# Dynamic products over 1024 pixels at once, x loaded ahead of the image transfers, a place for every row operation

## What was changed

One VectorE instruction now takes a tap's 1024 pixels out of two neighbouring PSUM banks (18 products instead of 36 an image); TensorE still writes 512 at a time and waits for a free pair of banks at the first of two. The next x is loaded at position `LOAD_AT`, instead of behind the projected image's transfers; as the statistics' group product writes to a bank that the offset tiles use too, TensorE waits for all eight tiles to be read. Each of a unit's 1 to 5 VectorE instructions has a position of its own. All tables have new numbers.

```diff
                 replicate(f, 3)
+                yield LOAD_AT
+                if f + 1 < batches:
+                    load_x(f + 1)
                 yield STEP["L3"] + 8
...
                         .then_inc(s_imgw[slot], 16)
-                if f + 1 < batches:
-                    load_x(f + 1)
...
             def first(f):
                 yield FIRST_AT[1]
+                wait(pe, s_oms, f * TILES)
                 group_stats(f * 2 + 1, 4, OM + TG // 8)
...
-                    if i >= 4:
-                        pe.wait_ge(s_wu, f * 2 * K * TAPS + i - 3)
+                    if i >= 4 and h == 0:
+                        pe.wait_ge(s_wu, f * K * TAPS + i // 2 - 1)
                     pe.matmul(bank(4 + i % 4), w2x[:, half, tap, :], tr[:, h * HALF:(h + 1) * HALF],
...
-                for i in range(K * TAPS * 2):
-                    half, tap, h = i // (2 * TAPS), i // 2 % TAPS, i % 2
-                    if i % 4 == 0:
-                        yield STEP["dyn"] + i // 4 + 1
+                for i in range(K * TAPS):
+                    half, tap = i // TAPS, i % TAPS
+                    if i % 2 == 0:
+                        yield STEP["dyn"] + i // 2 + 1
                     wait(ve, s_v, summed)
-                    ve.wait_ge(s_w, f * 2 * K * TAPS + i + 1)
-                    o = acc[:, half, h * HALF:(h + 1) * HALF]
-                    t = o if tap == 0 else tmp[:, h, :]
+                    ve.wait_ge(s_w, f * 2 * K * TAPS + 2 * i + 2)
+                    o = acc[:, half, :]
+                    t = o if tap == 0 else work[:, 3 * N:4 * N]
+                    kernels = ps[:, 4 + 2 * (i % 2):6 + 2 * (i % 2), :].rearrange("p b (h w) -> p (b h) w", w=W)
                     vec.scalar_tensor_tensor(
-                        out=t.rearrange("p (h w) -> p h w", w=W), in0=bank(4 + i % 4).rearrange("p (h w) -> p h w", w=W),
-                        scalar=col("b2", half * TAPS + tap), in1=shifted(xvp, half, tap // 3, tap % 3, h * HR, HR),
+                        out=t.rearrange("p (h w) -> p h w", w=W), in0=kernels,
+                        scalar=col("b2", half * TAPS + tap), in1=shifted(xvp, half, tap // 3, tap % 3, 0, H),
                         op0=ALU.add, op1=ALU.mult).then_inc(s_wu, 1)
-                    if h == 1 and tap > 0:
-                        ve.wait_ge(s_wu, f * 2 * K * TAPS + i + 1)
-                        o = acc[:, half, :]
+                    if tap > 0:
+                        ve.wait_ge(s_wu, f * K * TAPS + i + 1)
...
                     for step, i in enumerate(TAPS_NEAR[u][1:]):
-                        if step:
-                            yield BUILD_AT[u][1]
+                        yield BUILD_AT[u][2 * step + 1]
                         done = multiply(i, spare)
+                        yield BUILD_AT[u][2 * step + 2]
                         ve.wait_ge(s_wb, done)
```

More of the change, by code:

```diff
@@ L77 @@
 BUILT = list(accumulate(2 * len(near) - 1 + (u % D == 0) for u, near in enumerate(TAPS_NEAR)))
-BUILD_AT = [(-27.568, -18.088), (-3.65, 0.4), (4.295, 5.235), (6.856, 7.897), (8.27, 9.55), (9.65, 11.567), (16.873, 19.899), (21.014, 25.039), (28.99, 36.011), (42.209, 42.219), (42.229, 42.239), (42.249, 42.269), (44.966, 46.127), (48.404, 50.609), (54.101, 55.088), (56.039, 56.049), (61.002, 63.623), (68.693, 73.381)]
-SUM_AT = [-40.692, -18.635, 6.421, 10.796, 10.806, 13.533, 21.326, 29.5, 34.371, 40.044, 40.557, 44.731, 47.438, 55.385, 57.187, 66.178, 67.988, 87.974]
@@ L81 @@
[L81 to L99, removed]
+BUILD_AT = [(-43.063,), (-15.311, -11.903, -5.665), (-2.435, -1.849, -1.839, 1.685, 2.512), (2.598, 2.608, 2.618, 2.628, 2.954), (7.196, 7.206, 7.216, 7.226, 7.955), (11.56, 12.715, 12.725, 12.735, 12.745), (15.114, 15.657, 16.969, 20.197, 20.926), (21.439, 21.449, 21.459), (28.179,), (42.284,), (42.294, 42.304, 42.314), (42.324, 43.613, 43.748, 45.758, 45.768), (45.778, 45.788, 46.296, 46.306, 46.778), (47.657, 48.765, 50.094, 50.104, 50.447), (53.712, 55.278, 55.288, 55.298, 56.628), (56.638, 56.648, 56.658, 56.768, 56.778), (62.176, 62.186, 62.196), (69.234,)]
@@ new lines @@
+SUM_AT = [-45.011, -28.423, 6.838, 6.848, 9.307, 18.508, 22.894, 29.355, 33.097, 41.894, 43.463, 44.122, 47.998, 54.177, 56.592, 65.896, 66.943, 86.828]
+KEEP_AT = [-53.144, -37.216, 1.807, 8.304, 12.288, 19.793, 22.835, 30.26, 39.276, 43.847, 43.908, 44.088, 47.921, 55.791, 58.746, 64.633, 67.271, 74.319]
+STORE_AT = [-51.907, -38.116, 6.42, 6.43, 7.801, 12.415, 34.225, 34.235, 38.938, 42.505, 42.643, 46.552, 50.723, 56.141, 56.151, 69.997, 71.586, 76.412]
+SECOND_HATS_AT = 30.662
+SAMPLE_AT = [(9.244, 18.735), (34.775, 36.258), (54.724, 60.988), (76.982, 86.848)]
@@ new lines @@
+ONEHOT_AT = [20.968, 30.675, 54.81, 68.677]
+CHUNK_AT = [17.858, 39.096, 46.723, 52.428]
+EVICT_AT = [(14.996, 21.171), (31.826, 36.482), (57.098, 63.495), (74.035, 74.877)]
+BAND_AT = [-3.022, 17.19, 45.902, 60.922]
+PROJECT_AT = [20.197, 36.826, 64.676, 80.326]
+RESULT_AT = [26.298, 50.68, 65.498, 77.664]
+STORED_AT = [23.835, 41.387, 64.151, 77.83]
+RANKS_AT = [-29.584, -4.604]
+LIST_AT = -11.201
+POINTERS_AT = [2.562, 17.347]
+PLACES_AT = [6.357, 18.349]
+VALUES_AT = 13.478
+TURNED_AT = [17.488, 17.498]
@@ L103, in merged @@
+MIXED_AT = [-5.189, 6.906]
+FIRST_AT = [67.954, 71.705, 72.21, 73.135, 73.605]
+LOAD_AT = 53.942
 def merged(*streams):
```

## The program it belongs to

```
x += attention over channels: q = W x + b; softmax(q q^T) q
x += D4 involution: t = relu(gn(d4(x, w1))); weights = w2 t + b2 (9 taps, 2 groups);
     out = sum over taps of weights[tap] * shifted(d4(x, w_v))[tap]
x += depthwise 3x3, BN, relu, prune; pointwise, BN, relu, prune
x += deformable convolution (DCNv3): xproj = x in_w + in_b (the projected image);
     depthwise 3x3, LayerNorm, GELU; offsets and softmaxed masks, 16 groups x 9 taps;
     bilinear samples of xproj at the offset places, mask-weighted sum, out_w
```

## Where the time went without the edit

| | |
|---|---|
| median of 3 runs | 5145.61 us (5139.66 to 5161.02) |
| profiled execution | 5135.12 us, its span 5133.3 us |
| mean granted TensorE clock | 0.854 of full speed |
| busy: TensorE, VectorE, ScalarE, GpSimd | 3638.0, 3661.7, 1755.8, 356.5 us |
| transfers | 663.34 MB, 129 GB/s over the span |
| statistics of x begin, three rounds in sequence | 2345.24, 2643.69, 2946.30 us |

### One profiled run, no edit

The page is one execution under the profiler, slowest core; times in us unless marked ns, Lnnn a source line. Parts: engine busy times, 40 slices in busy tenths (PEclk is TensorE's granted clock), DMA queues, the critical chain, the costliest instruction groups (busy, mean ns, idle before and its releaser), DMA issues.

```text
span 5133.3 us, 53915 instructions
## 1 busy us (share of the span) xinstructions
PE 3638.0 (71%) x20052; PEld 2004.3 (39%) x20052; DVE 3661.7 (71%) x4996; ACT 1755.8 (34%) x2417; POOL 356.5 (7%) x245
## 2 busy tenths in 40 slices
PE   5566676877767687677868767676876778687543
PEld 2232334434343444434344343434434343344332
DVE  5278786867878686786868678686867868687732
ACT  1233333333333433333343243334334333433410
POOL 0000000100000000000000000000000000000001
PEclk9778798988989798888989889898988989899776
DMA  9324345364544536455353644535364453646563
GB/s 421 117 54 88 101 106 147 82 165 122 132 125 98 151 85 166 122 122 134 90 158 88 165 123 116 136 85 165 90 165 122 114 138 82 167 91 157 131 157 91
DMA packets 648677, 663.34 MB, mean 129 GB/s; under 512 B 467872, under 2 KB 549792, under 8 KB 644448
## 3 DMA queue, kind: packets, MB, share of 16 engines
q1 hardware_dynamic: 644432, 652.45, 49.1%
q0 software_dynamic: 3984, 7.45, 0.5%
HBM read 280.10 MB, written 275.78 MB: 108 GB/s over the span
## 4 chain that ended last, share of the span: by engine, by line
PE 29%; DVE 25%; SPq 15%; ACT 12%; DMA 9%; issue 8%; POOL 2%; DVEq 0%; ACTq 0%; POOLq 0%
PE ps L572 8%; SPq L518 5%; DVE work L962 5%; DVE work L953 4%; SPq L457 3%; SPq L470 3%; DMA near<-img_dram 3%; PE ps L707 3%; PE ps L784 3%; DVE spread L1247 3%; DVE partial L1236 3%; DMA x<-x_in 3%; PE ps L759 2%; PE ps L637 2%; SPq L489 2%
## 5 line engine op out<-in xcount | busy, mean ns | idle before, releaser
L759 PE MATMUL ps<-spread,cst 128*128 128x448 f32 x576 | 341.5, 680 | 435.1 <-DVE spread L1236 302.4
L1247 DVE TENSOR_TENSOR spread<-spread,partial 128x1344 f32<-128x1344 f32 x384 | 598.3, 1558 | 13.3
L1236 DVE TENSOR_TENSOR partial<-haty,hatx 128x1344 f32<-128x1344 f32 x384 | 596.5, 1553 | 5.0
L637 PE MATMUL ps<-work,w2x 128*128 128x512 f32 x1152 | 536.8, 606 | 75.1 <-DVE work L953 64.0
L1236 DVE TENSOR_TENSOR spread<-haty,hatx 128x1344 f32<-128x1344 f32 x288 | 445.5, 1556 | 194.6 <-ACT qx L1408 64.1
L1490 ACT ACTIVATE partial<-spread 128x128 f32<-128x128 f32 x288 | 124.2, 431 | 1097.7 <-PE ps L761 1069.3
L795 PE MATMUL ps<-samp,wout 128*128 128x256 f32 x1024 | 278.0, 420 | 226.4 <-ACT samp L1506 220.6
L953 DVE SCALAR_TENSOR_TENSOR work<-ps,cols,qx 128x512 f32<-128x512 f32 x576 | 405.4, 746 | 15.3 <-PE ps L637 5.5
L784 PE MATMUL ps<-band,near 128*16 128x96 f32 (+1 forms) x8192 | 277.4, 300 | 123.5 <-DMA near<-img_dram 108.9
L572 PE MATMUL ps<-xp,wts 128*128 128x512 f32 x640 | 327.7, 664 | 41.3 <-ACT work L1417 28.5
L637 PEld LDWEIGHTS ps<-work,w2x 128*128 128x128 f32 x1152 | 205.9, 189 | 385.4 <-DVE work L953 234.4
(11 more groups left out here) (254 smaller groups left out, 5785.1 us busy)
## 6 DMA issues: line engine op xcount, KB each, us to landing
band<-taps_dram SPq DMA_DIRECT2D x512, 384.0 KB
taps_dram<-partial SPq DMA_DIRECT2D x1280, 48.0 KB
work<-xp SPq DMA_DIRECT2D x128, 396.0 KB, 6.7
near<-img_dram SPq DMA_DIRECT2D x256, 128.0 KB
qx<-xp SPq DMA_DIRECT2D x64, 396.0 KB, 5.4
img_dram<-band SPq DMA_DIRECT2D x6, 4096.0 KB, 42.8
taps_dram<-band SPq DMA_DIRECT2D x6, 4096.0 KB, 87.1
om_now<-om SPq DMA_DIRECT2D x32, 576.0 KB, 4.9
```

The lines of the kernel that those rows point to most:

```text
L637: pe.matmul(bank(4 + i % 4), w2x[:, half, tap, :], tr[:, h * HALF:(h + 1) * HALF], start=True, stop=True).then_inc(s_w, 1)
L759: pe.matmul(bank(1, inner), ident, parts[:, 1, :], start=True, stop=False)
L1236: return build(vec.tensor_tensor(o, haty[:, :, 3 * i:3 * i + 3, :].rearrange("p e j a -> p j e a"), cells, ALU.mult))
L1247: done = build(vec.tensor_tensor(total, total, spare, ALU.add))
```

## On the chip

The edit saved 2.4% of the run time.

The changed kernel takes 5027.92 us, median of 4 runs (5010.79 to 5032.74), beside 5142.64 for the kernel before (5138.33 to 5161.02, 4 runs): a ratio of 0.9764, 95% interval 0.9731 to 0.9798. 5028 was forecast. The total came out; half of the terms behind it did not, and the experiments show which. The granted TensorE clock hardly moved: 0.854 of full speed before, 0.862 after, and a kernel of experiment 5 was slower at 0.864.

The account below looks back on a forecast made before the run. The bound was taken as a chain of waits, no single engine. Terms -37 - 85 - 9 + 14 + 13 - 13 = -117 took 5135 to 5018 us; adding 10.5 to reach the median gave 5028, range 4965 to 5115.

Parts of the forecast that it names:

- Step 1: VectorE's dynamic products: one 1024-pixel product takes 1.28 us instead of 1.41 for two, 37 us saved (0 to 52).
- first rival: Wide products save nothing, as two banks cost as two or TensorE's coarser pairs starve VectorE: 5065 us, chance 0.14.
- Step 2: Load of x issued behind the L3 copies, statistics ahead of tile 0: the 73.2 us wait goes, 85 us saved.
- third rival: Wait for x becomes a wait for half 0's copies, sharing the engines: 5134 us, no change, chance 0.12.
- Step 3: New positions in all engines' tables, most instructions keeping their neighbours: items summing to -9 + 14 + 13 - 13 us.
- a: Unit 3's sum and eviction move ahead of the transposes; VectorE's wait before unit 5 shrinks: 0.6 a round, 9 us saved.
- e: Fourth quarter's evictions on ScalarE go ahead of the far-point count: 0.9 us a round, 13 us saved.
- b: ScalarE's eviction of unit 11 precedes the first ReLUs, which wait for a store: 0.5 us, hidden.
- c: Second quarter's result moves to unit 13's end and SP stands still for it: 1.0 a round, 14 us lost.
- d: Third quarter's second sampling part moves behind half 0's depthwise product on TensorE: 0.9 a round, 13 us lost.
- Another move that I had called free: Other single places only reorder work in stretches that VectorE fills anyhow: 0.
- fourth rival: Fourth quarter's evictions, ahead of count and hats on ScalarE, wait for sampling that needs `near`: slower, 5238 us, chance 0.07.

Follow-up runs that it names:

- experiment 5: Changed kernel with the second quarter's result back in the middle of unit 13: 5019.50 us; with units 7 and 8's sums moved out of the dynamic products: 5044.91 us.
- experiment 4: Kernel before with wide products, x ahead and ScalarE's three new positions: 5050.56 us; with SP's two new positions as well: 5028.52 us.

## Afterwards

### Why the prediction was right, and where it was not

Its mechanism for x and its price for the product were right; that the total came out was luck, as wrong sizes cancelled. In us of the runs' medians:

| step | predicted | measured alone | measured last, on top of the other two |
|---|---|---|---|
| 1, wide products | -37 | -10 | -13 to -33 |
| 2, x ahead | -85 | -72 | -8 to -29 |
| 3, places | +5 | -87 | -51 |

The last column goes by the ratios (0.9764 from 0.9828, 0.9821 and 0.9864); where it has a range, its small end is the rounds' mean (1.03 x 13 and 0.65 x 13).

*Step 1.* The product's 1.28 was right (1283 ns); the first rival's "two banks cost as two" is ruled out, its "coarser pairs starve VectorE" is half true. The term that failed is TensorE's: "I take 0", with 6 us as the far end. The slack was worked out for a tap with an add on either side, 3.7 us. A pair and a sum were put 0.15 us over it "if the pair before came just in time"; it came so, but the second half's first tap has no add, and there the sum cost 0.87; two waits of 0.43 at the start were not foreseen. The stretch from the products to x's update gave 1.0 an image, 16 us of the 37. "All on the chain" failed too: alone, 21 us in that stretch were 10 at the end. By the Trainium skill (VectorE: DVE Perf Modes, "The TRN2 errata — SBUF-src ops pay a fixed extra latency per instruction") a larger tile pays the fixed price once: 0.21 saved a product, an estimate of 1.20 us for the wide one. The trace has 1.283, so less is saved, 0.13.

*Step 2.* x's wait went whole, tiles came 1.45 apart, statistics ahead of tile 0. The stretch from tile 0 to the mask's maximum lost 5.1 us with x alone, 66 in 13 rounds, of the 85 forecast. The term that was too small is the new wait, "about 0.8 us": from the last tile to the mask's maximum it took 0.63 us before and 2.43 with x alone, 1.8 more, which is 13 of the missing 19. The third rival's wait for copies did not come from x: in the mean of 13 rounds the depthwise product of half 0 waited 0.78 us for them before and 1.03 with x alone, which is nearer "not delayed at all" than 4.9 more. In the changed kernel it waits 1.59, and with the places alone 1.45, so the rest is the places' doing. What the step left out, and what later kept the evictions from paying beside the early x, is what comes next on GpSimd. It named the image rows as "awaited there by GpSimd's point codes alone, which are read some 20 us later", and did not ask what stands behind the codes on GpSimd: the root.

*Step 3.* "Most instructions keep their neighbours. Those that don't" was the step that failed. The list a to e is of instructions that pass others of their own table or of `side`; it lacks SP's result store, which passed x's load (54 us with the band's move), and it has the evictions' move only as "ahead of the far-point count", 0.9 us, where they also passed the norm and the exponential (35 us alone; the hats' stretch is 2.4 shorter in the whole). Of the list:
- a: forecast 0.6 a round, measured 1.05 (VectorE's mean wait ahead of unit 5, 1.08 before and 0.03 after); the stretch that holds it is 1.1 shorter, 59.87 to 58.75. The stretch behind it, score maximum to product, is 0.8 longer, of which 0.4 is the wait ahead of the first product; whether the rest is TensorE's sum, as the step feared, was not tried. The row that answers to the earlier trace rows, now without a wait:

```profile
2371.72 1.56 DVE L1239 TENSOR_TENSOR spread<-haty,hatx 128x1344 f32<-128x1344 f32 x1
```

- b: larger than the 0.5 said, and not seen in the stretch. ScalarE's eviction of unit 11 waited 13.13 us for a store in the round shown and VectorE 3.72 for the ReLUs (in the mean of 13 rounds 2.54, before 0.09), yet the stretch that holds it is 0.4 shorter. ScalarE, then VectorE, in the changed kernel:

```profile
2789.59 0.45 ACT L1493 ACTIVATE partial<-spread 128x128 f32<-128x128 f32 x1 [13.13 <-DMA taps_dram<-partial]
```

```profile
2792.17 2.49 DVE L978 TENSOR_REDUCE small<-qx 128x1 f32<-128x1024 f32 x2 [3.72 <-ACT qx L1431]
```

- c: forecast 1.0 a round. By the one position (experiment 5) x-middle is stored 0.7 later; against the kernel before it is 0.1. In the measured time nothing shows, but 14 us is within the interval. SP's stall grew by 2.7, not "near 4 us", and that "SP is the bound" there is not borne out.
- d: forecast 0.9; the wait from the depthwise product's end to the mean product grew from 0.80 to 1.47 us, 0.7. Another move that I had called free works against it: by the rows the third quarter's first eviction no longer stands ahead of the norm, and the projected image comes 2.0 sooner (not tried apart). It does not pay all back: from L989 to LayerNorm's centring it is 39.4 before and 40.5 after, and the 0.8 gained behind that is not explained.

TensorE around that place in the changed kernel:

```profile
2837.36 5.25 PE L710 MATMUL ps<-work,wdw 96*32 96x512 f32 x48 [1.92 <-DMA work<-xp]
2842.41 1.75 PE L787 MATMUL ps<-band,near 128*16 128x96 f32 x64
2844.08 3.70 PE L575 MATMUL ps<-qx,cst 128*128 128x512 f32 x8
```

The fourth rival's price did not fall due: the fourth quarter's evictions were done before the count. No term had the 12.6 us of the last stretch, and their cause is open.

By the ratios wide and x together are worth 70 us (0.9864) and the places 51 on top, 121 in all (115 by the medians); forecast were 122 and a loss of 5. The two errors of opposite sign, 52 us too much and 56 too little, hid each other.

### What to carry to other kernels

Two edits that shorten the same wait do not add up, so price each by what is late next, and follow that next engine's queue past the instruction that waits: here the root behind the point codes. When positions change, compare each engine's whole order before and after, pair by pair, instead of looking for the moves that seem large; a store passing a load on one queue was worth more than the edit that the change is named for. A wait on the issuing queue beside busy transfers may cost little, as the issues behind it can go faster: here a stall of 4.1 us cost 0.7.

### What the runs showed of the hardware that was not expected

A three-operand VectorE instruction of 1024 elements takes 1283 ns with one operand in two PSUM banks, and 1282 with all of them in SBUF.

VectorE's mask subtraction took 3.26 us instead of 1.36 when it began 0.06 us after GpSimd's point codes (2.11 us), as the rows of experiment 4 show. By the Trainium skill (SBUF — State Buffer, "Who interferes with whom") a VectorE instruction with two SBUF inputs is kept out until a GpSimd instruction that reads SBUF has ended. The trace agrees: 2.05 until the codes' end and 1.36 make 3.41, about the 3.26 seen. In all seven rounds of that kernel in which the codes still ran, the subtraction's extra time is 0.13 to 0.15 us less than what was left of them. It works the other way round too: in the kernel with wide products and x, where the subtraction began first (838.26) and kept its 1.36, the codes took 3.27:

```profile
838.32 3.27 POOL L1555 TENSOR_TENSOR big<-cst 128x1152 f32<-128x1152 f32 x1 [23.09 <-DMA img_dram<-big]
```

The depthwise product of half 0 took about 5.25, 6.95 or 8.4 us from round to round. TensorE in a long one, in the kernel with the result moved back, then the granted clock (the third number from the end of a row) of that stretch and of the short one of the changed kernel shown above:

```profile
2256.35 8.36 PE L710 MATMUL ps<-work,wdw 96*32 96x512 f32 x48 [2.13 <-DMA work<-xp]
```

```profile
2256.40:2264.50 8.10, 8.10 (x48) 2.23 (x52) 4.58 (x3) 0.93 (x2) 0.00 (x0) 0.61 0.72 173
2837.40:2842.60 5.20, 5.20 (x57) 2.02 (x61) 4.59 (x3) 1.18 (x2) 0.00 (x0) 1.00 0.84 227
```

A clock of 0.61 of 2.4 GHz means that most of the stretch ran at 1.2, after a wait of 2.13 us for copies; the rows of 6.95 have 0.75. The wait alone does not decide it: a round with 2.23 was followed by 5.25. Eight of 13 rounds of that kernel took longer than 5.26 us, five of the changed kernel, one of the kernel before. In that kernel the stretch from the projected image to tile 0 is 41.5 us in the mean of the eight and 37.8 in the other five, so this is likely a part of why a round differs by some us from the next.
